# Summing products on TensorE instead of VectorE in a mixed recurrence and expert kernel on eight cores

## The chip, the cores and the metric

The kernel runs on all 8 cores of one Trainium2 chip. The metric is the device time of the slowest core in microseconds; the time before is the median of three runs. A core has TensorE (PE, with its weight loads as PEld), VectorE (DVE), ScalarE (ACT), GpSimd (POOL) and SyncE (SP), which issues nearly all DMAs. Each engine runs its own list of instructions in order and waits on semaphores for the others.

## The reference

One layer of a network on x of 4 x 1024 x 128: a gated recurrence over time (16 heads of width 8), then a mixture of 8 experts and one shared expert. Cut to what matters:

```python
for t in time:                     # per batch and head, S is 8 x 8
    Sa = S @ a_t
    S = S * exp(w_t) + outer(Sa, b_t) + outer(v_t, k_t)
    o_t = S @ r_t
normed = (o - mean(o)) * rsqrt(var(o) + GN_EPS) * gn_w + gn_b   # per head
x = x + ga * ((normed * g) @ W_o.T + b_o)
h = layernorm(x) * (1 + cb) + sb
logits = relu(h @ Wr1 + br1) @ Wr2 + br2        # two experts chosen of eight
out = silu(h @ Ws1 + bs1) @ Ws2 + bs2           # the shared expert
for e in range(8):
    out = out + weight_e * (silu(h @ We1[e] + be1[e]) @ We2[e] + be2[e])
x = x + gb * out
```

## The kernel before

Two cores share a batch. Every core goes through 8 tiles of 128 time steps: tiles 0 to 3 are the first half of the sequence, which it needs for the state alone, and tiles 4 to 7 are its own. Each tile's 128 steps are 16 chunks of 8.

Per tile there are these stages. The front projects x to a, b, w, k, v (and r, g for own tiles) on PE. A tree of three levels (l = 0, 1, 2) then joins steps to pairs, fours and eights: POOL multiplies (`pool_q`, L945 and L946), PE sums over a head (`pe_sq`), DVE forms rank products (`dve_rank`, L1161 and L1165) into `terms_kq`, POOL adds the decayed term to them (`pool_dkq`, L998), and DVE sums the 2, 3 or 5 terms into the new Q and K columns of `send` (`dve_kq`, L1193). Own tiles have the same tree for P (`pool_p`, `pe_sp`, `dve_rankp`, `dve_scores`, `dve_p`), whose scores also go into `o_terms`. SP then sends Q and K to `ops` in 8 DMAs (`sp_send`). From `ops` come the transition matrices M (a product of 8 terms for each element on DVE for tiles 0 to 4, L1212, on POOL for 5 to 7, L1025, then a sum of 9 terms on DVE, `dve_mr`, L1218) and the products v K (`pool_u`, L1033), whose 8 terms PE sums (`pe_u`) and ACT copies. M goes out in 8 more DMAs (`sp_send_m`) to `moves`.

The state walks through 16 chunks of each tile on DVE, 128 steps in all: a product (`dve_move`, L1232) and a sum (`dve_add`, L1239), each of which waits for the other. For own tiles POOL multiplies the states (`pool_s`, L1042), DVE sums to o (`dve_o`, L1253), and o passes the group norm (`pe_center` to `dve_gate`, with a reciprocal on DVE, L1260, and a square root on ACT, L843), the output projection, the layer norm (`act_ln2`, L847), and the router. Each of the 9 experts of a tile takes four matmuls (`pe_hidden`), four Silu on ACT (L877), four matmuls (`pe_down`) and one addition on DVE (`dve_expert`). All is in fp32; a matmul shows as two records on PE.

The order on each engine is written out as a table, PLAN: for every kind of step a list of numbers, one for each tile (or part). `steps(engine)` sorts an engine's steps by these numbers; nothing else of them is used. `pe_warm` puts single products of a zero matrix (`nothing`) into PE's list, 63 in all, behind the first 18 of `pe_warm0`. The three PSUM banks of the experts are 0, 3 and 2, and bank 2 holds the P sums of the tree (`ps_p`) before: so the third expert of tile 4 waits for tile 7's last P products.

```python
if n_ == 2:
    pe.wait_ge(ev("rank_p2"), OWN)
    pe.wait_ge(ev("gv2"), OWN)
```

## Time and profile before

| what | before |
|---|---|
| median of three runs (lowest to highest) | 222.39 us (222.21 to 222.65) |
| profiled execution, its own time | 221.5 us |
| span of its slowest core (core 6) | 219.8 us |
| spans of the eight cores | 217.3 to 219.8 us |
| PE busy, records | 183.8 us (84%), 1294 |
| DVE busy, instructions | 155.2 us (71%), 629 |
| ACT busy, instructions | 116.7 us (53%), 317 |
| POOL busy, instructions | 108.1 us (49%), 217 |

The busy shares are means over a span whose halves differ: DVE and POOL have most of their work before about 137 us, the experts on PE and ACT have theirs behind it. The times of single instructions overlap a little on an engine, so sums of mean durations come out over its busy time. All rows are of core 6.

### The profile page before, as it was taken

The numbers are of one execution on the slowest core, as the hardware profiler recorded it, in microseconds if no ns is written. First come the engines' busy times: TensorE is split into PE (matmuls) and PEld (weight loads), VectorE is DVE, ScalarE is ACT, GpSimd is POOL, SyncE is SP. The second block draws the span as 40 slices with busy tenths as digits, with TensorE's granted clock in tenths as the row PEclk, the third lists the DMA queues.
The fourth block names the chain that finished last, engine by engine and source line by source line (L and its number), as shares of the span: only waits on it lengthen the run. The fifth ranks groups of instructions, "written<-read, shape, count | busy, mean of one in ns | idle before, by whom it ended". The sixth has DMA issues, their size and how long they took to land. (4 is left out here: it accounts for less than half of the span.)

```text
span 219.8 us, 4570 instructions; the slowest of 8 cores (217.3 to 219.8 us)
## 1 busy us (share of the span) xinstructions
PE 183.8 (84%) x1294; PEld 163.0 (74%) x1294; DVE 155.2 (71%) x629; ACT 116.7 (53%) x317; POOL 108.1 (49%) x217
## 2 busy tenths in 40 slices
PE   1998999799956887866378298999999899999994
PEld 1997787678854676655168196799989899989993
DVE  7335454989778989898988969999899653415212
ACT  5588989474251070000000104689959978996662
POOL 6013777999698999989699323371101100000000
PEclk9999999999978996999857859999999999999999
DMA  5889424157437463156373241506000000000000
GB/s 115 235 362 305 151 71 125 36 137 205 128 89 190 111 166 83 42 164 178 88 205 107 55 136 49 147 23 170 4 12 0 3 0 12 6 0 12 3 0 12
DMA packets 21816, 21.62 MB, mean 98 GB/s; under 512 B 2720, under 2 KB 21152, under 8 KB 21536
## 3 DMA queue, kind: packets, MB, share of 16 engines
q1 hardware_dynamic: 21504, 21.21, 34.8%
q8 instruction: 10, 0.16, 0.3%
q10 hardware_dynamic: 288, 0.13, 0.3%
q14 instruction: 14, 0.11, 0.2%
HBM read 6.39 MB, written 0.26 MB: 30 GB/s over the span
## 5 line engine op out<-in xcount | busy, mean ns | idle before, releaser
L877 ACT ACTIVATE late<-bank,vec 128x128 f32<-128x128 f32 x144 | 40.7, 374 | 8.1 <-PE bank L562 7.7
L562 PE MATMUL bank<-mul,ones_hd 128*128 128x128 f32 (+2 forms) x72 | 28.0, 480 | 13.6 <-POOL mul L946 8.1
L562 PE MATMUL bank<-late,w 128*128 128x128 f32 x288 | 37.8, 279 | 1.8 <-DVE x_tok L1353 1.7
L562 PE MATMUL bank<-w,late 128*128 128x128 f32 x288 | 37.7, 279 | 0.4 <-ACT late L877 0.2
L562 PEld LDWEIGHTS bank<-late,w 128*128 128x128 f32 x288 | 34.4, 192 | 3.0 <-DVE x_tok L1353 1.7
L562 PEld LDWEIGHTS bank<-w,late 128*128 128x128 f32 x288 | 34.5, 192 | 1.2 <-ACT late L877 0.7
L562 PE MATMUL bank<-nothing 128*128 128x128 f32 x162 | 28.4, 335 | 4.5 <-DVE nothing L1081 4.5
L562 PEld LDWEIGHTS bank<-nothing 128*128 128x128 f32 x162 | 27.4, 251 | 5.9 <-DVE nothing L1081 4.5
L1239 DVE TENSOR_REDUCE bank<-terms 128x8 f32<-128x72 f32 x128 | 29.4, 230 | 1.6
L832 ACT ACTIVATE terms<-bank 128x128 f32<-128x128 f32 x8 | 3.2, 403 | 49.8 <-DVE bank L1239 45.4
L1232 DVE TENSOR_TENSOR terms<-bank,moves 128x64 f32<-128x64 f32 x128 | 27.8, 217 | 1.6
L562 PEld LDWEIGHTS bank<-mul,ones_hd 128*128 128x128 f32 x72 | 11.9, 207 | 20.2 <-POOL mul L946 13.0
L1042 POOL TENSOR_TENSOR o_terms<-state_own,moves 128x512 f32<-128x512 f32 x8 | 8.6, 1080 | 30.0 <-DVE state_own L1246 30.0
L1353 DVE SCALAR_TENSOR_TENSOR x_tok<-bank,rt_w,x_tok 128x128 f32<-128x128 f32 x28 | 9.8, 349 | 18.4 <-PE bank L562 18.2
L1033 POOL TENSOR_TENSOR u_terms<-v,ops 128x1024 f32<-128x1024 f32 x8 | 19.0, 2372 | 3.0 <-issue 2.0
L562 PE MATMUL bank<-u_terms,ident 128*128 128x128 f32 x128 | 17.3, 292 | 3.1 <-POOL u_terms L1033 3.0
L562 PE MATMUL bank<-h,w_prev 128*128 128x128 f32 x96 | 19.1, 280 | 0.8 <-DVE o_terms L1148 0.4
L562 PEld LDWEIGHTS bank<-u_terms,ident 128*128 128x128 f32 x128 | 16.1, 205 | 3.8 <-POOL u_terms L1033 3.7
L562 PE MATMUL bank<-h,w_cur 128*128 128x128 f32 x96 | 18.6, 275 | 0.0
L1165 DVE TENSOR_TENSOR terms_kq<-bank,send 128x128 f32<-128x128 f32 (+1 forms) x32 | 14.2, 477 | 5.7 <-PE bank L562 5.7
L562 PEld LDWEIGHTS bank<-h,w_prev 128*128 128x128 f32 x96 | 14.6, 192 | 1.9 <-issue 1.1
L945 POOL TENSOR_TENSOR mul<-send 128x64 f32<-128x64 f32 (+2 forms) x24 | 12.8, 532 | 5.1 <-DVE send L1193 2.9
(173 smaller groups left out, 336.9 us busy)
## 6 DMA issues: line engine op xcount, KB each, us to landing
ops<-send SPq DMA_DIRECT2D x64, 128.0 KB, 2.5
w<-in_w SPq DMA_DIRECT2D x2, 2304.0 KB, 13.3
moves<-send SPq DMA_DIRECT2D x32, 128.0 KB, 2.4
moves<-send SPq DMA_DIRECT2D x32, 64.0 KB, 2.1
x_tok<-in_x SPq DMA_DIRECT2D x2, 256.0 KB, 4.8
late<-in_w SPq DMA_DIRECT2D x2, 256.0 KB, 5.3
late<-in_wmod SPq DMA_DIRECT2D x1, 256.0 KB, 5.6
out<-x_tok SPq DMA_DIRECT2D x4, 64.0 KB, 1.6
```

Of the source, the lines that this page charges most:

```text
L562: return pe.matmul(out, lhs_t, rhs, start=start, stop=stop)
L832: act.activation(terms[t % 2][:, :, :, K], ps_u.rearrange("p (c k) -> p c k", k=K), ACT.Copy).then_inc(ev("u_ready"), 1)
L877: act.activation(hid[n_ % 2][:, m, :], ps_ffn[n_ % 3][:, m * N:(m + 1) * N], ACT.Silu, bias=vec[:, BE1 + part * HB + m:BE1 + part * HB + m ...
L945: pool.tensor_tensor(products(mul[l][:, 0, 0, :], t, l), over_s(q_r, l), over_o(b_l, l), ALU.mult).then_inc(ev(f"mul_q{l}"), 1)
L1033: pool.tensor_tensor(u_terms[:, :, :].rearrange("p l (c k) -> p c k l", k=K), vals, keys, ALU.mult).then_inc(ev("u_mul"), 1)
L1042: pool.tensor_tensor(to, state, pulled, ALU.mult).then_inc(ev("s_terms"), 1)
L1165: dve.tensor_tensor(to, products(score[:, part], t, l), over_o(by, l), ALU.mult).then_inc(ev(f"rank_kq{l}"), 1)
L1232: dve.tensor_tensor(terms[t % 2][:, part, :, 0:K], state, by, ALU.mult).then_inc(ev("moved"), 1)
L1239: dve.tensor_reduce(slot(n_ + 1), terms[t % 2][:, part, :, :], AX.X, ALU.add).then_inc(ev("state_ready"), 1)
L1353: dve.scalar_tensor_tensor(out=to, in0=y, scalar=rt_w[t % 2][:, part:part + 1], in1=to, op0=ALU.mult, op1=ALU.add).then_inc(ev("y_acc"), 1)
```

## The change

- K and Q sums of tiles 3 to 6 (`KQ_PE`): the sum of 2, 3 or 5 terms at each tree level leaves DVE. PE adds the terms by products with the identity (`pe_kq`), and ACT copies the result from PSUM into `send` (`act_kq`).
- M sums of tiles 2 to 6 (`M_PE`): the sum of 9 terms is 9 matmuls with the identity (`pe_ms`) and one ACT copy (`act_m`). The terms are read as `m_terms[:, :, i]`, at a step of 9 numbers. The sum lies in the same PSUM bank as the v K sum, and each waits for the other's copy.
- v K sums of tiles 5 to 7 leave PE: POOL folds 8 terms to 4, 2 and 1 (`pool_ua`).
- Roots of tiles 5 to 7: the group norm's takes 11 small DVE steps (`dve_groot`: a bit-level first guess and three Newton steps) instead of a reciprocal and ACT's Sqrt, the layer norm's 8 (`dve_lroot`).
- `dve_rank1` and `dve_rank2` go through their products in the order in which these lie (by their sums), in every tile.
- The 63 single products of `pe_warm` are no longer in the table, and the whole table is new. PE has 645 matmuls instead of 647.

```diff
-KQ_LATE = 0
+U_LATE = 5
...
+KQ_PE = (3, 4, 5, 6)
+M_PE = (2, 3, 4, 5, 6)
...
+ROOT_LATE = PRE + 1
+ROOT_BITS = 1597463007.0
+
+GN_STEPS = [12 if t >= ROOT_LATE else 2 for t in range(PRE, TILES)]
+LN2_STEPS = [12 if t >= ROOT_LATE else 5 for t in range(PRE, TILES)]
...
-    "pe_warm": [9.8983, 10.0967, 10.295, 10.4933, 10.6917, 15.088, 15.446, 15.804, 16.162, 19.55, 19.96, 30.28, 46.015, 54.4625, 55.165, 55.8675,
...
+    "pe_ms": [56.36, 65.99, 74.32, 93.43, 113.3],
...
+TILES_OF = {"pe_ms": M_PE, "act_m": M_PE, "dve_mr": [t for t in range(TILES) if t not in M_PE]}
+TILES_OF.update({f"{e}_kq{l}": KQ_PE for e in ("pe", "act") for l in range(LEVELS)})
+TILES_OF.update({f"dve_kq{l}": [t for t in range(TILES) if t not in KQ_PE] for l in range(LEVELS)})
+FIRST = {"dve_bcopy": 0, "dve_m": 0, "pe_u": 0, "act_u": 0, "dve_ginv": PRE, "dve_inv2": PRE, "act_ln2": PRE}
...
         bank = [ctx.enter_context(nc.psum_tensor(f"bank{i}", [128, 512], F32)) for i in range(8)]
         ps_u = bank[1][:, 0:N]
+        ps_m = bank[1][:, N:2 * N]
         ps_p = bank[2]
...
             flat = terms_kq[l][:, :, :, :].rearrange("p x n s -> p x (n s)")
-            if t < KQ_LATE:
+            if t in KQ_PE:
                 return flat.rearrange("p x (s n) -> p x s n", n=N // 2)
             return flat.rearrange("p x (n s) -> p x s n", n=N // 2)
 
         def products(ap, t, l):
 
-            if t < KQ_LATE:
+            if t in KQ_PE:
                 return ap.rearrange("p (s g o) -> p s g o", s=2 ** l, o=2 ** l)
-            return ap.rearrange("p (g o s) -> p s g o", o=2 ** l, s=2 ** l)
-
-        def over_s(ap, l):
-
-            g = N >> (l + 1)
-            return bc(ap.rearrange("p (x g) o -> p x g o", x=1), [128, 2 ** l, g, 2 ** l])
-
-        def over_o(ap, l):
-
-            return bc(ap.rearrange("p g (s x) -> p s g x", x=1), [128, 2 ** l, N >> (l + 1), 2 ** l])
+            return pairs(ap, l)
+
+        def rank_terms(t, l, x):
+
+            terms_ = terms_by_sum(t, l)[:, x, 0:2 ** l, :]
+            if t in KQ_PE:
+                return terms_.rearrange("p s (g o) -> p s g o", o=2 ** l)
+            return terms_.rearrange("p s (g o) -> p g o s", o=2 ** l)
+
+        def over_s(ap, t, l):
+
...
-                    wait(pe, "u_ready", t)
+                    bank_read()
                     for i in range(L):
                         last = mm(ps_u, ident[:, :], u_terms[:, i, :], start=i == 0, stop=i == L - 1)
                     last.then_inc(ev("u_summed"), 1)
                     summed = t + 1
+                if step == "pe_ms":
+                    m_multiplied(pe, t)
+                    pe.wait_ge(ev("m_diag"), t + 1)
+                    bank_read()
+                    for i in range(L + 1):
+                        last = mm(ps_m, ident[:, :], m_terms[:, :, i], start=i == 0, stop=i == L)
+                    last.then_inc(ev("m_sum"), 1)
+                    moved = t + 1
...
                     if step == f"act_kq{l}":
-                        act.wait_ge(ev(f"kq_sum{l}"), t + 1)
+                        act.wait_ge(ev(f"kq_sum{l}"), KQ_PE.index(t) + 1)
+
+                        wait(act, f"mul_p{l}", 2 * (own(t) + 1))
+                        if l > 0:
+                            wait(act, f"rank_p{l - 1}", own(t) + 1)
                         act.activation(right_q_left_k(t, l), ps_kq(t)[:, 0:N].rearrange("p (x g o) -> p x g o", x=2, o=2 ** l), ACT.Copy)\
                             .then_inc(ev(f"kq_new{l}"), 1)
+                if step == "act_m":
+                    act.wait_ge(ev("m_sum"), M_PE.index(t) + 1)
+                    if t >= SENDS:
+                        act.wait_ge(ev(f"m_sent{t % 2}"), 16 * K * ((t - SENDS) // 2 + 1))
+                    act.activation(region(t, M0), ps_m, ACT.Copy).then_inc(ev("m_ready"), 1)
...
+                    act.wait_ge(ev("gn_step"), sum(GN_STEPS[:own(t) + 1]))
                     wait(act, "gn_turned", own(t))
                     by_head = gn_inv[:, own(t), :].rearrange("p (h o) -> p h o", o=1)
-                    act.activation(gn_wide[:, :].rearrange("p (h k) -> p h k", k=K), bc(by_head, [128, HEADS, K]), ACT.Sqrt)\
-                        .then_inc(ev("gn_wide"), 1)
+                    wide = gn_wide[:, :].rearrange("p (h k) -> p h k", k=K)
+                    if t < ROOT_LATE:
+                        act.activation(wide, bc(by_head, [128, HEADS, K]), ACT.Sqrt, scale=float(K)).then_inc(ev("gn_wide"), 1)
+                    else:
+                        act.activation(wide, bc(by_head, [128, HEADS, K]), ACT.Copy, scale=K ** 0.5).then_inc(ev("gn_wide"), 1)
...
                 if step == "pool_u":
-                    wait(pool, "u_summed", t)
+                    if t <= U_LATE:
+                        wait(pool, "u_summed", t)
+                    else:
+                        wait(pool, "u_ready_late", t - U_LATE)
...
+                if step == "pool_ua":
+
+                    n_ = t - U_LATE
+                    if part == 0:
+                        pool.wait_ge(ev("u_mul"), t + 1)
+                        pool.tensor_tensor(u_terms[:, 0:4, :], u_terms[:, 0:4, :], u_terms[:, 4:8, :], ALU.add).then_inc(ev("u_fold"), 1)
+                    if part == 1:
+                        pool.wait_ge(ev("u_fold"), 2 * n_ + 1)
+                        pool.tensor_tensor(u_terms[:, 0:2, :], u_terms[:, 0:2, :], u_terms[:, 2:4, :], ALU.add).then_inc(ev("u_fold"), 1)
+                    if part == 2:
+                        pool.wait_ge(ev("u_fold"), 2 * n_ + 2)
+                        wait(pool, "state_ready", (t - 1) * C)
+                        left, right = [u_terms[:, i, :].rearrange("p (c k) -> p c k", k=K) for i in range(2)]
+                        pool.tensor_tensor(terms[t % 2][:, :, :, K], left, right, ALU.add).then_inc(ev("u_ready_late"), 1)
...
         def _(dve):
+            def root_seed(y, x):
+
+                return dve.tensor_scalar(y.bitcast(I32), x.bitcast(I32), -0.5, ROOT_BITS, ALU.mult, ALU.add)
...
-                            to = to[:, part, 0:h, :].rearrange("p s (g o) -> p s g o", o=h)
-                            dve.tensor_tensor(to, products(score[:, part], t, l), over_o(by, l), ALU.mult).then_inc(ev(f"rank_kq{l}"), 1)
+                            dve.tensor_tensor(rank_terms(t, l, part), products(score[:, part], t, l), over_o(by, t, l), ALU.mult).then_inc(ev(f"rank_kq{l}"), 1)
...
-                        dve.wait_ge(ev("u_ready"), t + 1)
+                        if t < U_LATE:
+                            dve.wait_ge(ev("u_ready"), t + 1)
+                        else:
+                            dve.wait_ge(ev("u_ready_late"), t - U_LATE + 1)
...
+
                     dve.wait_ge(ev("gn_var_mm"), m + 1)
-                    dve.tensor_scalar(gn_var[:, m, :], ps_var, 1.0 / K, GN_EPS, ALU.mult, ALU.add).then_inc(ev("gn_var"), 1)
+                    dve.tensor_scalar(gn_var[:, m, :], ps_var, K * GN_EPS, None, ALU.add).then_inc(ev("gn_step"), 1)
                 if step == "dve_ginv":
-                    dve.wait_ge(ev("gn_var"), m + 1)
-                    dve.reciprocal(gn_inv[:, m, :], gn_var[:, m, :]).then_inc(ev("gn_inv"), 1)
+                    dve.wait_ge(ev("gn_step"), sum(GN_STEPS[:m]) + 1)
+                    dve.reciprocal(gn_inv[:, m, :], gn_var[:, m, :]).then_inc(ev("gn_step"), 1)
+                if step == "dve_groot":
+                    dve.wait_ge(ev("gn_step"), sum(GN_STEPS[:m]) + part + 1)
+                    x, half, y, t1 = gn_var[:, m, :], gn_half[:, m, :], gn_inv[:, m, :], gn_tmp[:, m, :]
+                    if part == 0:
+                        root_seed(y, x).then_inc(ev("gn_step"), 1)
+                    elif part == 1:
+                        dve.tensor_scalar(half, x, -0.5, None, ALU.mult).then_inc(ev("gn_step"), 1)
+                    elif part % 3 == 2:
+                        dve.tensor_tensor(t1, y, half, ALU.mult).then_inc(ev("gn_step"), 1)
+                    elif part % 3 == 0:
+                        dve.tensor_tensor(t1, t1, y, ALU.mult).then_inc(ev("gn_step"), 1)
+                    else:
+                        dve.scalar_tensor_tensor(out=y, in0=t1, scalar=1.5, in1=y, op0=ALU.add, op1=ALU.mult).then_inc(ev("gn_step"), 1)
                 if step == "dve_gn":
```

How the table moves instructions, at three places. On DVE, around the M product of tile 4 (`ops0`), while the state goes through tile 2 or before; `send1`, `send2` are tiles 5 and 6. Before:

```order
L1165 TENSOR_TENSOR terms_kq1<-bank6,send1 128x2x64
L1239 TENSOR_REDUCE bank7<-terms0 128x8
L1212 TENSOR_TENSOR m_terms<-bank7,ops0 128x128x8
L1232 TENSOR_TENSOR terms0<-bank7,moves0 128x8x8
L1193 TENSOR_REDUCE send1<-terms_kq1 128x2x32x2
L1239 TENSOR_REDUCE bank7<-terms0 128x8
L1218 TENSOR_REDUCE send0<-m_terms 128x128
L1232 TENSOR_TENSOR terms0<-bank7,moves0 128x8x8
L1199 TENSOR_REDUCE send1<-terms_p1 128x32x2
L1239 TENSOR_REDUCE bank7<-terms0 128x8
```

After:

```order
L1317 TENSOR_TENSOR terms0<-bank7,moves0 128x8x8
L1327 TENSOR_REDUCE bank7<-terms0 128x8
L1297 TENSOR_TENSOR m_terms<-bank7,ops0 128x128x8
L1271 TENSOR_TENSOR o_terms1<-bank2,v 128x16x2x2 x2
L1257 TENSOR_TENSOR terms_p1<-bank2,send1 128x64x2
L1317 TENSOR_TENSOR terms0<-bank7,moves0 128x8x8
L1284 TENSOR_REDUCE send1<-terms_p1 128x32x2
L1327 TENSOR_REDUCE bank7<-terms0 128x8
L1210 TENSOR_SCALAR ab_floor0<-bank3 128x16
L1317 TENSOR_TENSOR terms0<-bank7,moves0 128x8x8
```

Between two steps of the state there stand small operations now; the Q and K sum of tile 5 and the M sum of tile 4 are gone from between them.

On PE, before the third expert of tile 4 (`bank2<-late,w1`); `mul2` are the products of tile 7's last tree level, `late` the inputs and hidden values of the experts. Before:

```order
L562 MATMUL bank2<-mul2,ones_hd 128x512
L562 MATMUL bank4<-ident,xn2 128x128
L562 MATMUL bank1<-nothing 128x128
L562 MATMUL bank4<-late,wr1 128x128
L562 MATMUL bank0<-late,w1 128x128 x4
L562 MATMUL bank4<-wr2,rt_h0 128x8
L562 MATMUL bank3<-late,w1 128x128 x4
L562 MATMUL bank2<-late,w1 128x128 x4
L562 MATMUL bank0<-w2,late 128x128 x4
```

After:

```order
L601 MATMUL bank0<-late,w1 128x128 x4
L601 MATMUL bank2<-mul1,ones_hd 128x256
L601 MATMUL bank4<-wr2,rt_h0 128x8
L601 MATMUL bank3<-late,w1 128x128 x4
L601 MATMUL bank0<-w2,late 128x128 x4
L601 MATMUL bank1<-m_terms,ident 128x128 x9
L601 MATMUL bank2<-mul2,ones_hd 128x512
L601 MATMUL bank4<-ident,rt_w0 128x128
L601 MATMUL bank6<-mul2,ones_hd 128x512
L601 MATMUL bank3<-w2,late 128x128 x4
L601 MATMUL bank4<-o,center 128x128
L601 MATMUL bank2<-late,w1 128x128 x4
```

The M sum of tile 6, tile 7's last two tree sums, the router's turn and the centering of tile 5 (`bank4<-o,center`) now stand between the second expert and the third, and two experts have finished their second half before it.

On POOL, around tile 4's state products (`o_terms0<-state_own0`). Before:

```order
L969 TENSOR_TENSOR send3<-send3,lam1 128x32x2
L1033 TENSOR_TENSOR u_terms<-v,ops0 128x128x8
L1025 TENSOR_TENSOR m_terms<-send2,ops0 128x128x8
L998 TENSOR_TENSOR terms_kq2<-send3,lam2 128x128
L945 TENSOR_TENSOR mul2<-send3 128x4x64
L946 TENSOR_TENSOR mul2<-send3 128x4x64
L1042 TENSOR_TENSOR o_terms0<-state_own0,moves0 128x8x8x8 x2
```

After:

```order
L1124 TENSOR_TENSOR o_terms0<-state_own0,moves0 128x8x8x8
L1101 TENSOR_TENSOR u_terms<-v,ops1 128x128x8
L1049 TENSOR_TENSOR lam2<-lam1 128x32
L1063 TENSOR_TENSOR terms_kq0<-send3,dec 128x128
L1107 TENSOR_TENSOR u_terms<-u_terms 128x512
L1049 TENSOR_TENSOR lam_chunk1<-lam2 128x16
L1110 TENSOR_TENSOR u_terms<-u_terms 128x256
L998 TENSOR_TENSOR send3<-r_rank,r_dec 128x128
L1115 TENSOR_TENSOR terms1<-u_terms 128x128
L1023 TENSOR_TENSOR mul0<-send3 128x64
L1024 TENSOR_TENSOR mul0<-send3 128x64
```

`u_terms` and `m_terms` of tile 6 (`ops0`, `send2`) and tile 7's tree (`send3`) were ahead of tile 4's state products. Now these come first, and the v K product of tile 5 with its three folds and tile 7's tree from its first P level on follow.

## Rows read from the trace of the kernel before

**Rows 1.** windows of 20 us; the columns stand in the first row

```profile
core 6: us, PE busy (x) PEld busy (x) DVE busy (x) ACT busy (x) POOL busy (x), PEclk, DMA share, GB/s
...
80.00:100.00 20.00, 14.90 (x78) 11.49 (x78) 18.33 (x82) 2.66 (x5) 18.82 (x42) 0.91 0.40 105
100.00:120.00 20.00, 13.79 (x68) 10.96 (x66) 17.32 (x70) 0.40 (x1) 18.08 (x28) 0.74 0.57 154
120.00:140.00 20.00, 14.59 (x77) 11.97 (x78) 17.80 (x71) 6.04 (x19) 5.75 (x9) 0.83 0.35 93
```

**Rows 2.** chain that ended last: start us, length us, what

```profile
197.44 16.78 PE bank L562 x148
...
217.50 0.29 DVE x_tok L1362
```

**Rows 3.** timeline of PE at tile 4's first experts: start us, length us, operation

```profile
136.46 2.03 PE L562 MATMUL bank<-late,w 128*128 128x128 f32 x16
```

**Rows 4.** windows before and behind the third expert's start

```profile
47.50:136.80 89.30, 66.79 (x371) 53.89 (x370) 77.99 (x306) 16.93 (x45) 71.15 (x133) 0.87 0.48 126
137.40:217.80 80.40, 76.77 (x642) 73.32 (x641) 49.27 (x226) 62.95 (x191) 10.05 (x7) 1.00 0.10 27
```

**Rows 5.** timeline of DVE, first state step and last part of tile 7's tree

```profile
47.54 0.22 DVE L1232 TENSOR_TENSOR terms<-bank,moves 128x64 f32<-128x64 f32 x1
...
136.71 0.41 DVE L1186 TENSOR_TENSOR o_terms<-bank,v 128x256 f32<-128x256 f32 x1
```

**Rows 6.** lines of DVE by form: busy us, mean ns | idle before

```profile
L1239 DVE TENSOR_REDUCE bank<-terms 128x8 f32<-128x72 f32 x128 | 29.4, 230 | 1.6
L1232 DVE TENSOR_TENSOR terms<-bank,moves 128x64 f32<-128x64 f32 x128 | 27.8, 217 | 1.6
L1218 DVE TENSOR_REDUCE send<-m_terms 128x128 f32<-128x1152 f32 x8 | 10.7, 1343 | 0.0
...
L1165 DVE TENSOR_TENSOR terms_kq<-bank,send 128x256 f32<-128x256 f32 x16 | 9.3, 627 | 1.9 <-PE bank L562 1.9
L1193 DVE TENSOR_REDUCE send<-terms_kq 128x128 f32<-128x640 f32 x8 | 6.5, 809 | 0.0
L1212 DVE TENSOR_TENSOR m_terms<-bank,ops 128x1024 f32<-128x1024 f32 x5 | 6.1, 1218 | 2.7 <-DMA ops<-send 1.6 <-issue 1.1
...
L1193 DVE TENSOR_REDUCE send<-terms_kq 128x128 f32<-128x384 f32 x8 | 4.4, 552 | 0.5 <-POOL mul L959 0.4
L1193 DVE TENSOR_REDUCE send<-terms_kq 128x128 f32<-128x256 f32 x8 | 3.3, 412 | 0.0
...
L1172 DVE TENSOR_TENSOR terms_p<-bank,send 128x256 f32<-128x256 f32 x4 | 1.7, 414 | 0.0
...
L1260 DVE RECIPROCAL gn_inv<-gn_var 128x16 f32<-128x16 f32 x4 | 1.0, 246 | 0.0
```

**Rows 7.** timeline of POOL around tile 4's state products

```profile
113.96 2.36 POOL L1033 TENSOR_TENSOR u_terms<-v,ops 128x1024 f32<-128x1024 f32 x1
...
120.35 1.07 POOL L1042 TENSOR_TENSOR o_terms<-state_own,moves 128x512 f32<-128x512 f32 x1
122.45 1.07 POOL L1042 TENSOR_TENSOR o_terms<-state_own,moves 128x512 f32<-128x512 f32 x1 [1.03 <-DVE state_own L1246]
...
130.64 0.31 POOL L1009 TENSOR_TENSOR terms_p<-send,lam 128x64 f32<-128x64 f32 x1 [6.74 <-issue]
...
131.50 0.64 POOL L959 TENSOR_TENSOR mul<-send 128x256 f32<-128x256 f32 x1
```

**Rows 8.** timeline of PE, a run of warming products

```profile
113.27 4.48 PE L562 MATMUL bank<-nothing 128*128 128x128 f32 x20
```

**Rows 9.** window with the last half clock before the experts

```profile
126.00:132.50 6.50, 6.43 (x28) 5.96 (x28) 4.65 (x26) 0.31 (x1) 1.72 (x4) 0.55 0.46 125
```

**Rows 10.** timeline of the SP queue, the first M transfer

```profile
40.98 5.02 SPq L552 DMA_DIRECT2D moves<-send  x8
```

**Rows 11.** lines of ACT between 137.4 and 217.8 us

```profile
L877 ACT ACT_TABLE_LOAD x6 | 7.7, 1283 | 0.1
```

319 lines of the change are left out of this document (181 added, 138 removed), and 98 rows, old and new, of the table PLAN.

## The prediction

> **What bounds the kernel now.** I read the windows of 20 us first, then the chain that ended last, then the order of work around the first expert. Up to about 120 us DVE is busy 17.3 to 18.3 us and POOL 18.1 to 18.8 us of each 20; PE has gaps, and part of its busy time is the warming products [rows 1]. The chain's last stretches are PE runs of expert matmuls, closed by one DVE addition that ends at 217.79 us [rows 2]. So there are two halves: the recurrence, bound by DVE and POOL together, and the experts, bound by PE.
>
> The hinge is the third expert of tile 4. It needs the PSUM bank that tile 7's last P sums use, so it can't start before tile 7's tree is read out. It starts at 137.44 us, halfway through a run of 16 records of which the second expert has the first eight [rows 3]; the last tree operation on DVE starts at 136.71 us [rows 5]. From there to the end are 80.35 us. PE is busy 76.8 of these, at the full clock throughout [rows 4]. I therefore forecast two numbers: when the third expert starts, and how long PE needs from there.
>
> **DVE up to the third expert.** Counted in the two orders from the first state step (47.54 us, [rows 5]) to tile 7's last scores. Out: 3 Q and K sums at 0.412, 4 at 0.552 and 5 at 0.809, together 7.5 us; 6 M sums at 1.343, 8.1 us; one M product, 1.2 us, which goes ahead of the stretch [rows 6]; two rank products at 0.627 and three smaller operations, 2.4 us. In, because tiles 5 to 7 are walked and routed earlier relative to the tree: 7 state steps at 0.217 + 0.230, 3.1 us; one o sum, 1.2 us (as large a walk as the M product); 15 small router steps, 2.9 us, priced below the 0.246 us of a reciprocal [rows 6]; a copy and an expert addition, 0.6 us. Net 11.4 us of durations go. The stretch's 306 instructions have 96.9 us of mean durations, but take 89.3 us [rows 4], since an independent instruction starts before the last one has ended; at that ratio, 0.92, the net is 10.4 us (9.4 to 11.4).
>
> The new walk of the rank products has no row. From below it is worth nothing; from above, 256 products of the P tree, which are read in the order in which they lie, take 0.414 us where the Q and K ones take 0.627 [rows 6]. For the 8 that are left in the stretch that is 1.7 us. I take 1.4, near the P row, since it is the same operation on the same sizes.
>
> Against that, 2.8 us of DVE work (product and sum of tile 1's M, two rank products, less a sum) now stand ahead of the first state step. DVE waits there for transfers some of the time; I charge half, 1.4 us, of 0 to 2.8. DVE alone puts the third expert at 137.44 - 10.4 - 1.4 + 1.4 = 127.0 us.
>
> **POOL up to the third expert.** The last P products of tile 7 end at 131.50 + 0.64 = 132.14 us, and POOL had waited 1.03 and 6.74 us for DVE shortly before [rows 7]. Those waits go if DVE is early, which gives 124.4 us. Out of what stands ahead of them: the v K product of tile 6, 2.36 us, two Q products of 0.64 us or a little more, two small ones, together 4.6 us. In: one state product, 1.07 us, and tile 5's three folds. Folds have no row: the first is of the size of a state product (1.07), the second of a tree product (0.64), the third between 0.3 and 0.64 [rows 7], 2.2 us in all (1.5 if an addition in place is cheaper, 4 if POOL pays what the eight-term product costs per element). The last P product then ends at 132.14 - 7.77 - 4.6 + 3.3 = 123.1 us. From it to the third expert were 137.44 - 132.14 = 5.3 us, of a sum over 512 columns, two DVE operations and handovers. POOL puts the third expert at 128.4 us: POOL, not DVE, becomes the bound.
>
> **What is added on the way.** An M sum on PE is 9 matmuls. Contiguous ones run at 16.78 / 74 = 0.227 us [rows 2], so 2.0 us, and an ACT copy of about 0.4 us (the one ACT operation of 100 to 120 us took 0.40, [rows 1]), against 1.34 us on DVE: 1.1 us later for each tile. At half clock 20 records of the warming run are 10 matmuls in 4.48 us, 0.448 each [rows 8], and the sum takes 4.0 us. M's 8 transfers follow, 5.02 us of issue, and the first state step started 47.54 - 40.98 = 6.6 us after the first was issued [rows 5, 10]. Nothing on DVE now hides this for tile 5, whose M product is on POOL; I charge 0.5 us of 0 to 3, since tile 7's tree fills DVE meanwhile. A Q and K level on PE (2, 3 or 5 matmuls, a copy, two handovers) is about 0.5 us later than on DVE; POOL's work for other tiles hides it, as POOL is 90% busy [rows 1], and if that cover fails 12 levels cost up to 6 us. The M sum of tile 6 stands on PE directly ahead of tile 7's last sums: 0.5 us of 0 to 4. The third expert: 128.4 + 1.0 = 129.4 us.
>
> M's terms are read at a step of nine numbers, and no row has a matmul with such an input. From below it costs what a contiguous one does, 0.227; the nearest row with a scattered read is the rank product, 0.627 against 0.414, 1.5 times, and 0.34 us a matmul would make an M sum 3.1 us; I leave my 0.5 as it is, because only tile 6's is ahead of something late. The Trainium skill speaks against this edit: its page "Advanced Engine Details and Errata", section "Memory Cachelines", says that SBUF gives its full rate only while accesses stay in one line of 16 bytes, with at least two hits on each, and a step of 36 bytes never does. By that rule each of the 45 matmuls of M is slower, by the contiguous row none is, and this trace can't decide between them.
>
> **From the third expert to the end.** In the order, 320 matmuls stood from there on, and 302 do now: the eight of tile 7's v K sum are POOL's, and ten expert, centering and turn matmuls are done before. Before, 320 x 0.227 = 72.6 us, and 7.7 us of small waits and the closing DVE steps. Now 302 x 0.227 = 68.6 us. Of the waits I take 7.0: six table loads of ACT at 1.283 us stand among the Silu [rows 11], and they go, with those of the roots; but DVE gets 38 Newton steps for tiles 5 and 6 beside the state and the expert additions, some 7.5 us, and PE can wait for a late tile 5 or 6 (5 to 11 us for this term). A Newton chain of 11 steps at about 0.2 us lasts as long as the reciprocal, table load and root that it replaces, so the norm's own delay doesn't change.
>
> End of the last DVE step: 129.4 + 68.6 + 7.0 = 205.0 us, against 217.8 us, 12.8 us less. The profiled execution took 221.5 us, so 208.7 us; the median of the runs was 0.9 us above it, so **209.6 us**.
>
> **Rivals.** *The clock stays down.* Without the 63 warming products PE is idle more between 100 and 130 us. Before, the granted clock was 0.74 of full in 100 to 120 us and 0.55 in 126 to 132.5 us even with them, and full behind that [rows 1, 9]. If the experts start at 1.2 GHz, their first 6 to 7 us of stretch cost 3 more, and tile 7's sums and the M sums ahead, at twice the time, another 3 to 4: 6.5 us, 216 us. For it: the trace shows drops wherever PE was sparse. Against: 85 new matmuls are spread over the same stretch, as many as leave it.
>
> *The experts wait for tile 5 or 6.* State steps that wait for M's transfers in each of tiles 5, 6 and 7, with Newton steps between them, would hold PE at a centering product, which stands in its list ahead of experts. Two such waits of 2 to 3 us are 5 us: 214.5 us. For it: these centerings now stand close behind the state. Against: DVE has 11 us less to do by then.
>
> *PE becomes the bound of the recurrence, and it is slower.* In the 89.3 us before the third expert PE was busy 66.8 [rows 4]. Warming products out and sums in, it has about 4 us more to do in 8 us less, so some 10 us are free. An M matmul at x us takes 45 (x - 0.227) more. The sum of free time and gain, 23 us, is used up at 0.74 us a matmul, 3.3 times the contiguous one; at 0.8 us the kernel takes about 225 us. For it: the scattered read, at half clock as well. Against: the scattered read on DVE costs 1.5 times, not 3.
>
> *The hinge doesn't move.* If tile 7's tree, pushed behind tile 4's work, ends as late as before, only the 18 matmuls go, 4.1 us: 218.3 us.
>
> **Chances.** The forecast with its own range of 205.5 to 213: 0.68. Clock 0.10, waits for a late tile 0.09, hinge 0.03, slower 0.05; quicker than 205.5, where waits vanish: 0.05. A difference under 0.2% can't be told from none in this kernel; of the forecast's and rivals' edges I give it 0.01, so faster 0.94, same 0.01, slower 0.05. The range that leaves out 2 in 10: 205 to 217 us, which takes in the clock and late-tile cases.
>
> **What would show it.** The third expert (the first run into bank 2 with expert weights) at 128 to 131 us; POOL with no wait over 2 us between 60 us and tile 7's last P product, and that product's end near 123; M sums of 2.0 to 3.1 us on PE; PE's 302 matmuls in 74 to 77 us behind the hinge; no root table loads behind tile 4. The prediction is wrong if the clock column shows half clock inside the experts, if PE waits over 3 us in all for centering, or if the M sum's matmuls take over 0.45 us.

## The result and the profile after

The changed kernel is faster: its ratio to the kernel before is 0.9703 (95% interval 0.9665 to 0.9741), which with 222.3 us before makes 215.7 us. Its median over all executions, 218.9 us, includes two in which the cores of a die ran at a lower clock than the rest; the ratio leaves such executions out. The forecast was 209.6 us with a range of 205 to 217: the direction and the range held, but the gain is 6.6 us where 12.8 were forecast. The profiled execution took 216.27 us, with a span of 214.5 us.

The windows of 20 us of core 0, its slowest core (the columns stand in the first row; they answer to [rows 1]):

```profile
core 0: us, PE busy (x) PEld busy (x) DVE busy (x) ACT busy (x) POOL busy (x), PEclk, DMA share, GB/s
...
80.00:100.00 20.00, 17.64 (x111) 15.28 (x109) 16.61 (x79) 6.87 (x19) 14.38 (x32) 0.91 0.51 133
100.00:120.00 20.00, 12.77 (x53) 9.67 (x54) 16.49 (x70) 3.83 (x10) 18.60 (x31) 0.80 0.39 106
120.00:140.00 20.00, 20.00 (x120) 18.25 (x121) 15.19 (x68) 8.75 (x29) 13.51 (x17) 0.86 0.24 64
```

TensorE has moved up between 80 and 100 us, and from 120 us on it is never idle, where before it had 14.6 us of work in those 20. VectorE is down from 18.3 and 17.3 us. So the work did move; the start of the third expert followed by 3.5 us and not by the 8.0 us of the forecast. The timeline of TensorE on the same core (start us, length us, operation):

```profile
123.79 0.44 PE L601 MATMUL bank<-wr,rt_h 128*128 128x8 f32 x2
124.08 1.93 PE L601 MATMUL bank<-late,w 128*128 128x128 f32 x8
125.85 1.06 PE L601 MATMUL bank<-w,late 128*128 128x128 f32 x8
126.74 4.31 PE L601 MATMUL bank<-m_terms,ident 128*128 128x128 f32 x18
130.87 1.04 PE L601 MATMUL bank<-mul,ones_hd 128*128 128x512 f32 x2
...
133.98 1.13 PE L601 MATMUL bank<-late,w 128*128 128x128 f32 x8
```

The last row is the third expert: 133.98 us (before 137.44, forecast 129.4). Ahead of it the M sum of tile 6 takes 4.31 us, 0.48 us for each of its nine matmuls, and tile 7's last P sum waits behind it. GpSimd had ended that sum's second product at 125.40 + 0.69 = 126.09 us:

```profile
125.40 0.69 POOL L1024 TENSOR_TENSOR mul<-send 128x256 f32<-128x256 f32 x1
```

The forecast had 123.1 us there. So of the 4.6 us by which the third expert is late, 3.0 lie ahead of this product and 1.6 behind it: 7.9 us from its end to the third expert, where the forecast had 6.3. Two more rows of the same core show half clock ahead of the third expert and what stands behind it; they answer to [rows 4] and [rows 9]:

```profile
114.00:126.00 12.00, 8.72 (x36) 7.38 (x35) 8.27 (x45) 3.57 (x9) 10.65 (x20) 0.57 0.32 87
...
134.00:212.30 78.30, 72.49 (x605) 69.99 (x604) 53.78 (x249) 44.07 (x163) 13.81 (x13) 0.98 0.15 41
```

The first row, at 0.57 of full clock, was at the lower of the two levels (1.2 of 2.4 GHz) nearly throughout. Behind the hinge TensorE is busy 72.5 us in 78.3 (x605 counts records, two to a matmul). The last VectorE step ends at 212.57 us. The account against the forecast of 205.0 us: the third expert 4.6 us late, the part behind it 78.6 instead of 75.6 us, 3.0 more; together 7.6 us, as the profiled execution (216.27 against 208.7 us) has it.

What TensorE waited for behind 134 us (line waited for: us in total, times, longest us):

```profile
PE bank L601 <- DVE xn L1404: 2.7, 2, 2.4
PE bank L601 <- ACT gn_wide L909: 1.4, 2, 0.8
```

The wait of 2.4 us is for one VectorE instruction, tile 5's normalising step. Here it is, from the timeline of VectorE, and GpSimd's operations of those microseconds under it:

```profile
147.68 2.22 DVE L1404 TENSOR_SCALAR xn<-late,ln_mv,ln_rstd 128x128 f32<-128x128 f32 x1
149.82 1.34 DVE L1303 TENSOR_REDUCE send<-m_terms 128x128 f32<-128x1152 f32 x1
...
147.48 2.34 POOL L1101 TENSOR_TENSOR u_terms<-v,ops 128x1024 f32<-128x1024 f32 x1
149.90 1.27 POOL L1107 TENSOR_TENSOR u_terms<-u_terms 128x512 f32<-128x512 f32 x1
```

The same step takes 0.34 us for the other tiles. It starts while GpSimd multiplies v and K of tile 7 and ends just as that product ends. It was so on all eight cores. The router steps of tile 4 (0.55 us instead of 0.23, at 126.17 and 126.77 us) and a Newton step of tile 6 (1.05 instead of 0.17 us, beside a state product) show the same. Sums do not: VectorE's sum of M's terms, the second row, takes 1.34 us beside GpSimd's first fold, as it did before (1.343 us in [rows 6]), with both its ends in SBUF.

The cores differ: the third expert starts between 129.37 us (core 2) and 135.24 us (core 6), and the span is 208.2 us on core 2 and 214.5 us on core 0. That core 2 has the 129.4 us of the forecast is luck: its last P product ended at 121.89 us, 1.2 earlier than forecast, and 7.5 us passed behind it, 1.2 more than forecast. And the kernel's time is that of the slowest core.

Part of that spread is made early. Between 22 and 28 us seven of the eight cores have a stretch at half clock that core 2 has not, and they take their first state step later (core 0's row, then core 2's, of each kind):

```profile
22.00:28.00 6.00, 5.05 (x29) 4.70 (x28) 2.27 (x8) 4.07 (x10) 5.18 (x13) 0.72 0.95 330
22.00:28.00 6.00, 5.83 (x44) 5.26 (x45) 3.86 (x12) 5.09 (x14) 5.53 (x15) 1.00 0.74 231
...
49.82 0.21 DVE L1317 TENSOR_TENSOR terms<-bank,moves 128x64 f32<-128x64 f32 x1
47.21 0.21 DVE L1317 TENSOR_TENSOR terms<-bank,moves 128x64 f32<-128x64 f32 x1
```

In the kernel before no core has such a stretch, and the first state step comes at 46.3 to 47.7 us. The variants of the changed kernel below are all alike up to there. In their profiled executions and the two of the changed kernel, the first state step comes at 46.8 to 47.6 us on the 20 cores without the stretch and at 48.6 to 50.8 us on the 68 with it. So two variants can differ by 1 to 2 us at the third expert through this alone, and where they do it is said.

### The profile page after: what moved, and what is told of

It reads as the page before. It is cut to its first block, busy times and chain, and to the rows that moved or that the text cites. A ratio compares the mean times of both kernels' runs of the same rounds, so it can differ in the third digit from the quotient of the medians.

```text
span 214.5 us, 4611 instructions; the slowest of 8 cores (208.2 to 214.5 us)
## 1 busy us (share of the span) xinstructions
PE 186.5 (87%) x1290; PEld 169.7 (79%) x1290; DVE 154.1 (72%) x663; ACT 104.2 (49%) x316; POOL 113.8 (53%) x226
## 4 chain that ended last, share of the span: by engine, by line
PE 23%; DVE 19%; issue 5%; ACT 3%; SPq 2%; DMA 1%; POOL 0%; DVEq 0%; ACTq 0%
PE bank L601 23%; DVE bank L1327 3%; DVE terms L1317 3%; SPq L591 2%; ACT late L942 1%; DVE xn L1404 1%; DVE o L1341 1%; DMA moves<-send 1%; DVE x_tok L1469 1%; DVE ln_tmp L1396 1%; DVE ln_rstd L1398 1%; DVE gn_inv L1362 1%; DVE late L1375 1%; DVE ln_stats L1378 0%; DVE rt_w L1458 0%
## 5 line engine op out<-in xcount | busy, mean ns | idle before, releaser
L601 PE MATMUL bank<-late,w 128*128 128x128 f32 x288 | 38.9, 286 | 0.3 <-DVE x_tok L1466 0.3
L601 PEld LDWEIGHTS bank<-late,w 128*128 128x128 f32 x288 | 36.2, 200 | 0.8 <-DVE x_tok L1466 0.6
L601 PE MATMUL bank<-mul,ones_hd 128*128 128x128 f32 (+2 forms) x72 | 26.2, 464 | 2.0 <-POOL mul L1011 1.3
L601 PE MATMUL bank<-m_terms,ident 128*128 128x128 f32 x90 | 21.9, 412 | 3.6 <-DVE m_terms L1297 3.6
L601 PEld LDWEIGHTS bank<-m_terms,ident 128*128 128x128 f32 x90 | 19.1, 244 | 5.3 <-DVE m_terms L1297 4.1
L601 PEld LDWEIGHTS bank<-mul,ones_hd 128*128 128x128 f32 x72 | 13.1, 215 | 6.3 <-POOL mul L1011 2.2
L1010 POOL TENSOR_TENSOR mul<-send 128x64 f32<-128x64 f32 (+2 forms) x24 | 12.2, 507 | 9.1 <-DVE send L1224 5.6
L601 PEld LDWEIGHTS bank<-h,w_cur 128*128 128x128 f32 x96 | 15.3, 201 | 0.0
L1250 DVE TENSOR_TENSOR terms_kq<-bank,send 128x128 f32<-128x128 f32 (+1 forms) x32 | 10.4, 351 | 3.4 <-PE bank L601 3.3
L884 ACT ACTIVATE send<-bank 128x128 f32<-128x128 f32 x12 | 3.4, 285 | 18.3 <-PE bank L601 14.7
L1011 POOL TENSOR_TENSOR mul<-send 128x64 f32<-128x64 f32 (+2 forms) x24 | 12.2, 506 | 0.0
## 6 DMA issues: line engine op xcount, KB each, us to landing
ops<-send SPq DMA_DIRECT2D x64, 128.0 KB, 2.5
moves<-send SPq DMA_DIRECT2D x32, 128.0 KB, 2.4
```

The costliest lines, as they stand in the source:

```text
L601: return pe.matmul(out, lhs_t, rhs, start=start, stop=stop)
L884: act.activation(right_q_left_k(t, l), ps_kq(t)[:, 0:N].rearrange("p (x g o) -> p x g o", x=2, o=2 ** l), ACT.Copy)\
L1010: pool.tensor_tensor(products(mul[l][:, 0, 0, :], t, l), over_s(q_r, t, l), over_o(b_l, t, l), ALU.mult).then_inc(ev(f"mul_q{l}"), 1)
L1011: pool.tensor_tensor(products(mul[l][:, 0, 1, :], t, l), over_s(k_l, t, l), over_o(q_r, t, l), ALU.mult).then_inc(ev(f"mul_q{l}"), 1)
L1250: dve.tensor_tensor(rank_terms(t, l, part), products(score[:, part], t, l), over_o(by, t, l), ALU.mult).then_inc(ev(f"rank_kq{l}"), 1)
```

## The experiments

Every run was timed in five rounds against the kernel before. Ratios are to the kernel before, with 95% intervals; the chip or its hour differs between the groups of four, so a difference of under 0.5% between groups says little. The changed kernel was timed in the first group (0.972); the intervals of three variants (0.962, 0.963 and 0.9611) still touch its own at 0.966 to 0.968, so their gains of about 1% are likely and not certain.

**The changed kernel again.**

> The changed kernel itself once more, on the same chip and in the same rounds as the three variants behind it, so that they can be compared. Both theories: ratio to the kernel before 0.966 to 0.974, as in the first timing; core 0 or 6 slowest; 18 M records (9 matmuls) in about 4.35 us at full clock, 0.487 us a matmul; the third expert of tile 4 between 129 and 135 us by core.

Measured: 0.972 (0.966 to 0.978). The third expert started at 131.3 to 135.3 us by core. It repeats the first result.

**M's terms laid term by term.** The view of `m_terms` becomes, for the tiles of M_PE:

```diff
+        def m_view(t):
+            flat = m_terms[:, :, :].rearrange("p n s -> p (n s)")
+            if t in M_PE:
+                return flat.rearrange("p (s n) -> p n s", n=N)
+            return flat.rearrange("p (n s) -> p n s", n=N)
...
-                        last = mm(ps_m, ident[:, :], m_terms[:, :, i], start=i == 0, stop=i == L)
+                        last = mm(ps_m, ident[:, :], m_view(t)[:, :, i], start=i == 0, stop=i == L)
```

The products of VectorE and GpSimd write through the same view.

> The changed kernel with M's nine terms of tiles 2 to 6 laid one term behind the other (term outermost), so that TensorE reads each term's 128 numbers side by side; the product writes them at a step of 128 numbers, as v K's products are written already. Nothing else changes. Theory A (the step of nine numbers makes each M matmul 0.487 instead of 0.227 us, and TensorE, busy without a break from 119.8 us to the third expert, is what sets it): M sums take 2.0 us, the third expert comes 2.0 to 3.5 us earlier, ratio to the changed kernel 0.984 to 0.991. Rival B (the M matmul is slow for another reason, such as the moving data being written just before, or the sums wait for GpSimd and VectorE anyway): M sums stay above 4 us, or they take 2.0 us and the third expert moves less than 1 us; ratio 0.997 or more. Rival C: writing at a step of 128 numbers makes VectorE's M product slower than 1.22 us and eats the gain.

Measured: 0.972 (0.9662 to 0.9779), no difference to the changed kernel beside it. The timeline of TensorE on core 7 (its slowest):

```profile
125.97 2.17 PE L607 MATMUL bank<-m_terms,ident 128*128 128x128 f32 x18
...
129.65 0.49 PE L607 MATMUL bank<-ident,rt_w 128*128 128x128 f32 x2 [0.65 <-DVE rt_w L1464]
...
132.93 0.49 PE L607 MATMUL bank<-o,center 128*128 128x128 f32 x2 [1.04 <-DVE o L1347]
133.35 1.13 PE L607 MATMUL bank<-late,w 128*128 128x128 f32 x8
```

The step of nine numbers is what made the sum slow: 2.17 us instead of 4.31. But the third expert still starts at 133.35 us on this core, since TensorE now waits 0.65 and 1.04 us for VectorE ahead of it. VectorE and TensorE had been nearly level. Rival C is true too: VectorE's product, which now writes at a step of 128 numbers, takes 1.91 us for tiles 2 to 4 and 1.21 for tile 0, laid as before:

```profile
37.13 1.21 DVE L1303 TENSOR_TENSOR m_terms<-bank,ops 128x1024 f32<-128x1024 f32 x1
...
61.02 1.91 DVE L1303 TENSOR_TENSOR m_terms<-bank,ops 128x1024 f32<-128x1024 f32 x1 [1.72 <-issue]
```

GpSimd's product costs the same either way (2.36 us). Over the cores the third expert came 1.6 us earlier on average (131.6 against 133.2 us in the run beside it), the slowest core 2 us (133.35 against 135.32), and nothing of that shows in the time. Of the 1.6 us 1.0 was there at the first state step (48.5 against 49.5 us on average; three cores of this execution have no half clock at 22 to 28 us), so 0.6 us is left for the short sums, less what VectorE's slower products took.

**GpSimd's products of tile 7 earlier.**

```diff
-    "pool_m": [91.01, 110.4, 130.51],
+    "pool_m": [91.01, 110.4, 126],
-    "pool_u": [35.8, 45.48, 58.26, 63.95, 73.24, 99.94, 118.7, 133.2],
+    "pool_u": [35.8, 45.48, 58.26, 63.95, 73.24, 99.94, 118.7, 127],
```

> The changed kernel with GpSimd's M product and v K product of tile 7 moved ahead of tile 6's first state product in GpSimd's order (GpSimd idles 7.6 us just there). In the changed kernel tile 5's normalising step on VectorE, 0.34 us elsewhere, starts at 147.68 and ends at 149.90 us, with GpSimd's v K product from 147.48 to 149.82; TensorE waits 2.4 us for it and then runs at half clock for about 3 us. Theory A (a VectorE operation of this form, one tensor from and to SBUF with two scalars, stands still while GpSimd works on a tensor): the step takes 0.34 us again, TensorE's wait at tile 5's turn goes, the half clock behind it too, 2 to 3.5 us less, ratio to the changed kernel 0.984 to 0.991. Rival B (the step waits for something else that the records don't show, such as its own Newton chain): it stays at 2.2 us and the time is within 0.3%.

Measured: 0.962 (0.9562 to 0.9678). The direction is as theory A said, but the step still takes 1.1 to 1.8 us. The product moved ahead in GpSimd's order waits there for a transfer (6.5 us for the M product in front of it on core 0), so the v K product starts only 0.8 us ahead of VectorE's step instead of coming long before it. Core 0, VectorE's step and GpSimd's product:

```profile
144.99 1.64 DVE L1404 TENSOR_SCALAR xn<-late,ln_mv,ln_rstd 128x128 f32<-128x128 f32 x1
...
144.19 2.36 POOL L1101 TENSOR_TENSOR u_terms<-v,ops 128x1024 f32<-128x1024 f32 x1
```

On every core the step ends 0.07 to 0.09 us behind the end of that product, however much of it was left when the step started (lengths of 1.09 to 1.76 us). That fits theory A well and left the part that memory plays to be shown. From the third expert to the last matmul there are 73.9 to 75.4 us by core instead of 75.3 to 77.6.

**Warming products back.** 35 of them at 6, 6, 7 and 16, as `pe_warm` entries in the table.

> The changed kernel with 35 warming products back on TensorE: 6, 6 and 7 where it waits 1.7 to 2.2 us ahead of the M sums of tiles 2 and 4 and tile 7's turn, and 16 in tile 4's norm and router chain, where it waits 0.5 to 1.0 us six times (112 to 120 us). Theory A (the idle stretches bring the clock down, and at half clock 114 to 126 us of the changed kernel lose some 3 us ahead of the third expert): the granted clock there is 1.0, the third expert comes 2 to 3 us earlier, ratio to the changed kernel 0.985 to 0.992, and the spread between cores shrinks. Rival B (the clock falls whatever the engine does there, as it fell in the kernel before with 63 warming products): clock as before, and the products push the router chain back by up to 16 x 0.227 = 3.6 us; ratio 1.0 to 1.016.

Measured: 0.963 (0.9585 to 0.9675), against 0.972 in the same rounds. Windows of TensorE of core 3 of this run; under them the same windows of core 0 of the changed kernel (us, length, PE busy, clock, DMA share, GB/s):

```profile
80.00:100.00 20.00, 19.75 (x134) 1.00 0.53 143
100.00:120.00 20.00, 16.15 (x93) 0.91 0.39 105
120.00:130.00 10.00, 9.64 (x56) 1.00 0.02 4
```

```profile
100.00:120.00 20.00, 12.77 (x53) 0.80 0.39 106
120.00:130.00 10.00, 10.00 (x47) 0.71 0.00 0
```

The half clock in 114 to 126 us is gone, and the mean clock of the cores is 0.976 to 0.984, where it was 0.928 to 0.952 in the changed kernel beside it. The third expert came 1.3 us earlier on average (131.9 us), not 2 to 3: TensorE now waits about 1.0 us for tile 5's o sum on every core, the same wait as with the short M sum. So the forecast's rival, the clock that stays down, was at work; what these products gave back is near 1% of the time and not the 6.5 us that I gave it. The products stand behind 50 us, though, and the half clock at 22 to 28 us is on all eight cores of this execution too, with the first state step at 49.1 to 50.1 us. No run here put products ahead of it.

**Operands in PSUM.**

```diff
+        def x2_of(m):
+            return x2[:, m, :] if m < ROOT_LATE - PRE else bank[5][:, (m - 1) * 128:m * 128]
...
-                    x, half, y, t1 = gn_var[:, m, :], gn_half[:, m, :], gn_inv[:, m, :], gn_tmp[:, m, :]
+                    x, half, y, t1 = gn_var[:, m, :], bank[5][:, 384 + HEADS * m:384 + HEADS * (m + 1)], gn_inv[:, m, :], bank[5][:, 448 + HEADS * m:448 + HEADS * (m + 1)]
...
-                    dve.tensor_scalar(xn2[:, m, :], x2[:, m, :], ln2_mv[:, m, 0:1], ln2_rstd[:, one], ALU.subtract, ALU.mult)\
+                    dve.tensor_scalar(xn2[:, m, :], x2_of(m), ln2_mv[:, m, 0:1], ln2_rstd[:, one], ALU.subtract, ALU.mult)\
```

> The changed kernel; for tiles 5 to 7 the input of the normalising step (x2), and half and the temporary of the group norm's Newton chain, lie in a PSUM bank that is free by then instead of in SBUF; order and arithmetic unchanged. In the changed kernel tile 5's step (0.34 us elsewhere) takes 2.22 us beside GpSimd's v K product, and one Newton step of tile 6 takes 1.05 us beside GpSimd's state product. Theory A (a VectorE operation whose operands all lie in SBUF stands still while GpSimd works on a tensor; one that takes an operand from PSUM doesn't): both take 0.35 and 0.17 us with GpSimd's order unchanged, TensorE's wait at tile 5's turn falls from 2.4 to about 0.5 us and the one at tile 6's norm turn (0.85 us) goes, some cores lose a stretch of half clock behind it; ratio to the changed kernel 0.982 to 0.990, so 0.953 to 0.963 to the kernel before. Rival B (they wait for something else): unchanged lengths, 0.970 to 0.974.

Measured: 0.9501 (0.9441 to 0.956), some 211.3 us: this edit of a few operands comes out 2.2% under the changed kernel (0.9501 against 0.972), more than I expected of it. VectorE's timeline on core 5, its slowest, and GpSimd's beside it:

```profile
146.23 0.41 DVE L1407 TENSOR_SCALAR xn<-bank,ln_mv,ln_rstd 128x128 f32<-128x128 f32 x1
...
146.03 2.37 POOL L1104 TENSOR_TENSOR u_terms<-v,ops 128x1024 f32<-128x1024 f32 x1
```

```profile
133.00:206.70 73.70, 71.44 (x606) 68.72 (x604) 51.61 (x247) 44.48 (x163) 14.36 (x14) 1.00 0.16 43
```

The step stands in the middle of the same GpSimd product and takes 0.41 us, on all eight cores; the steps of tiles 6 and 7 take 0.40 and 0.41. The held Newton step of tile 6 takes 0.17 us again. Theory A holds for these two kinds of step: with one operand in PSUM the instruction is not held. For sums it is too wide, as the M sum above shows. From the third expert to the last expert matmul TensorE's idle time falls to 1.9 us from 5.1 (core 5 here, of which the last row shows the window, and core 0 of the changed kernel), and the clock is full there on all eight cores, where cores 0, 3 and 4 of the changed kernel had a stretch at half clock behind the long wait. The third expert, which this edit doesn't touch, came at 129.1 to 133.1 us by core, also earlier than in the run of the changed kernel (131.3 to 135.3), by 2.4 us on average. Of these, 1.5 us were there at the first state step (48.0 against 49.5 us on average), as five cores of this execution have no half clock at 22 to 28 us; that part of the 2.2% need not belong to the edit. The part behind the third expert is shorter by 2.9 us on average (73.3 against 76.1 us to the last matmul).

**M sums back on VectorE** (M_PE empty, `pe_ms` and `act_m` out, `dve_mr` at the same times of the table).

> The changed kernel with the M sums of tiles 2 to 6 back on VectorE (one sum of 1.34 us each, at the place in its order where TensorE's sum stood in time), everything else as changed. Theory A (that part of the change paid: VectorE loses 6.7 us of work and is full from 124 us to the third expert): third expert 1.3 to 3 us later, ratio to the kernel before 0.978 to 0.986. Rival B (it did not pay: each M sum takes TensorE 4.35 us, and tile 6's stands 126.7 to 131.1 us directly ahead of tile 7's last P sum, which was ready to start at 126.2 us): without it tile 7's last sums start 3 to 4 us earlier, and M reaches its queue 3 us earlier for every tile; ratio 0.955 to 0.970.

Measured: 0.9813 (0.975 to 0.9876), theory A. My reason for it was only half of it. Two windows of its core 7, with columns as in the last windows of TensorE alone, and a row of TensorE's timeline:

```profile
80.00:100.00 20.00, 14.80 (x75) 0.74 0.51 139
...
120.00:130.00 10.00, 7.89 (x30) 0.51 0.18 51
```

```profile
135.39 0.49 PE L599 MATMUL bank<-ident,rt_w 128*128 128x128 f32 x2 [3.23 <-DVE rt_w L1456]
```

TensorE waits 3.2 us for VectorE ahead of the third expert, which starts at 132.5 to 139.3 us. And without the M sums TensorE is at half clock some 1.7 times as long: mean clocks are 0.898 to 0.919 instead of 0.936 to 0.952. The M sums, slow as they are, keep TensorE at work where the warming products used to.

**The kernel before without warming products** (the `pe_warm` entries out).

> The kernel before without its 63 warming products, nothing else changed. Theory A (they hold the clock up and are worth their place): more stretches at half clock between 47 and 137 us, third expert 1 to 4 us later, ratio 1.005 to 1.018. Rival B (VectorE and GpSimd set that part, and the products bring nothing, or stand ahead of sums at half clock): within 0.3%, or faster by up to 0.8%. The experts behind the third are the same in both: 80.3 us.

Measured: 1.0237 (1.0181 to 1.0294), slower than theory A had it at the most. The clock of core 7 is 0.74, 0.66 and 0.74 in the windows of 20 us from 60 to 120, and 0.50 in 130 to 140 us:

```profile
80.00:100.00 20.00, 12.76 (x48) 0.66 0.30 81
...
130.00:140.00 10.00, 5.92 (x14) 0.50 0.29 82
```

The third expert starts at 139.5 to 144.2 us instead of 134.9 to 137.4, while the first state step is hardly later (46.6 to 48.1 us). So 63 products that compute nothing were worth 5 us in the kernel before, and the change, which takes them out, had to earn that back by sums that do TensorE's warming on the way.

**VectorE's order ahead of the hinge.** M's terms of tiles 5 and 6 alone are laid term by term, and

```diff
-    "dve_o": [96.58, 100.2, 116.7, 118.89, 134.45, 140.85, 153.04, 154.92],
+    "dve_o": [96.58, 100.2, 116.7, 120.1, 134.45, 140.85, 153.04, 154.92],
-    "pe_center": [101.48, 120.4, 142.33, 160.42],
+    "pe_center": [101.48, 120.7, 142.33, 160.42],
```

> The changed kernel with M's terms of tiles 5 and 6 laid term by term (their products are GpSimd's, which pays nothing for it), and tile 5's second o sum (1.21 us of VectorE) put behind tile 7's last scores instead of ahead of them, with its centering matmul behind the third expert. In the run with all M terms laid so, TensorE waited 1.04 us for that o sum, and VectorE was full for 9 us before it. Theory A (with the M sum short, VectorE's order ahead of the last scores sets the third expert): it comes 1.5 to 3.5 us earlier than in the changed kernel; ratio to the kernel before 0.957 to 0.965. Rival B (the later o sum holds tile 5's norm, and TensorE waits there for what it gained): third expert earlier, but time as changed, 0.968 to 0.972.

Measured: 0.9611 (0.9543 to 0.9679). The third expert starts at 126.0 to 132.8 us, 129.6 us on average, 3.6 us earlier than in the changed kernel, of which 1.1 were there at the first state step. Some 0.8 us of it is given back behind (76.3 to 77.9 us to the last matmul, 77.0 on average, against 76.2): tile 5's centering is later. Theory A holds, with a part of B.

**The walk alone.** The kernel before with the rank products (and GpSimd's Q products) walked along their sums:

```diff
-                            to = to[:, part, 0:h, :].rearrange("p s (g o) -> p s g o", o=h)
+                            to = to[:, part, 0:h, :].rearrange("p s (g o) -> p g o s", o=h)
```

> The kernel before with only the walk of the Q and K rank products and of GpSimd's Q products changed (sum index innermost, as the changed kernel has it for tiles not summed on TensorE). Theory A (VectorE sets the third expert together with GpSimd): the products of 256 take 0.41 instead of 0.63 us, those of 128 about 0.28, some 12 of them stand between the first state step and the third expert: 1.5 to 3 us earlier there, nothing behind; ratio 0.987 to 0.993. Rival B (TensorE at half clock and GpSimd hold tile 7's tree anyway): the products get shorter and the third expert moves less than 0.5 us, ratio 0.998 to 1.001.

Measured: 0.991 (0.9886 to 0.9934), 2.0 us. By form:

```profile
L1164 DVE TENSOR_TENSOR terms_kq<-bank,send 128x256 f32<-128x256 f32 x16 | 6.4, 418 | 3.4 <-PE bank L561 3.4
```

627 ns became 418 ([rows 6]). The third expert came 1.3 us earlier on average (135.3 against 136.6 us).

**Roots on ScalarE again** for tiles 5 to 7 of the changed kernel (ROOT_LATE = TILES).

> The changed kernel with the roots of tiles 5 to 7 back on ScalarE (reciprocals on VectorE, square root tables loaded among the Silu), the Newton steps gone. Theory A (the table loads, 1.28 us each and two per root with the load back, stand in the norm chains and hold Silu): TensorE waits for the norm turns and hidden activations of tiles 5 to 7, 1 to 4 us later behind the third expert, ratio to the kernel before 0.976 to 0.990. Rival B (the 57 Newton steps on VectorE, one of them held 1.05 us beside GpSimd, cost as much): 0.966 to 0.975.

Measured: 0.9939 (0.991 to 0.9968). Behind the third expert of core 1:

```profile
133.30:218.00 84.70, 75.15 (x606) 72.03 (x604) 45.81 (x198) 59.98 (x178) 14.32 (x14) 0.96 0.14 37
```

and what TensorE waited for there:

```profile
PE bank L597 <- ACT late L938: 5.3, 6, 1.6
PE bank L597 <- DVE xn L1400: 1.7, 2, 1.2
PE bank L597 <- ACT gn_wide L903: 1.4, 3, 1.1
```

Theory A, and more than it said: TensorE waits six times for Silu, and 84.7 us stand where 78.3 did. In the kernel before the same twelve table loads cost TensorE next to nothing; its longest wait there was 0.7 us. That order had been laid around them. The changed one is laid for a ScalarE without them. So 2.2% is what the Newton steps are worth in this order, and not what table loads cost as such. (The two runs compared are of different chips.)

**All of it together, without and with warming products.**

> The changed kernel with what has paid so far together: x2 and the Newton temporaries of tiles 5 to 7 in PSUM, M's terms of tiles 5 and 6 laid term by term, tile 5's second o sum behind tile 7's last scores and its centering behind the third expert, GpSimd's M and v K products of tile 7 ahead of tile 6's first state product. Theory A (the parts act at different places, so they add up): third expert as in the run with only the order changed (126 to 132.8 us by core), 73.5 us from it to the last expert matmul as in the run with PSUM; ratio 0.938 to 0.948. Rival B (the slowest core is set by stretches of half clock ahead of the third expert, which none of this removes): 0.947 to 0.955.

> The same with 35 warming products at the places of the earlier run. Theory A (half clock between 114 and 126 us, found in every core without them, goes; with the o sum moved, VectorE no longer pins the third expert at the place where the warmed run stood): third expert 129 to 131 us on all cores, spread between cores under 2.5 us, ratio 0.932 to 0.944. Rival B (the products delay tile 4's norm and router chain by what the clock gives): as the run without them or 0.3% above.

Measured: 0.9543 (0.951 to 0.9576) without and 0.9491 (0.9462 to 0.952) with 35 warming products, some 211.0 us. The first is in rival B's range, the second in neither. The parts did not add up: the version with PSUM operands alone (0.9501) is within the interval of the better one. The earlier third expert (128.0 to 131.5 us without warming) is spent on a new wait, TensorE at tile 5's experts for an expert addition of VectorE (core 4):

```profile
149.28 0.94 PE L610 MATMUL bank<-late,w 128*128 128x128 f32 x6 [0.62 <-DVE x_tok L1478]
```

This wait of 0.6 to 1.0 us is found on seven of the eight cores. In the warmed version the mean clock is 0.982 to 0.992, and yet the third expert starts no earlier than 129.0 to 132.2 us, TensorE waiting 1.8 us for the router's weights. All eight cores have half clock at 22 to 28 us again and take the first state step at 48.7 to 50.7 us, some 1.5 us later on average than in the run without warming; from there on both take 81 us to the third expert. What VectorE has to do by then decides the rest.

## Why the prediction was right, and where not

The time fell within the range, but not by the sum behind the forecast: little more than half of the gain came, and two of the prediction's own signs of being wrong did too. The M sum's matmuls took 0.48 us, over its 0.45, and three cores had half clock inside the experts.

**Counting VectorE's instructions** held up as a count: between the first state step and the third expert they have 85.5 us of durations on core 0, 12.5 less than before, where 11.4 and 1.7 for the walk were forecast. (The prediction's 96.9 us for the 306 instructions of before should read 97.9, which moves nothing.) VectorE is busy 69.9 us of that stretch instead of 78.6. But the stretch itself shrank from 89.9 to 84.2 us, half of the 11.8 that VectorE alone would have given, and on core 0 it began 2.3 us later than before. The walk was priced at 1.4 us of 0 to 1.7, and the products took 417 ns for 627, as P's did in [rows 6]; alone, the walk brought the third expert 1.3 us forward. The folds took 1.27, 0.73 and 0.46 us, 2.46 in all for an estimate of 2.2. GpSimd's two long waits of [rows 7] did go; on core 0 none over 2 us is left up to tile 7's last P product.

**"GpSimd becomes the bound"** was the wrong engine. Its last P product ended at 126.09 us instead of 123.1. Of these 3.0 us, 2.3 were there at the first state step (49.82 against 47.54 us), which goes with the half clock at 22 to 28 us; the sum for GpSimd had left that step where it was. The rest lies in the chain through the engines, on which TensorE has long steps at half clock: 0.57 of full clock from 114 to 126 us. With that clock up the third expert came 1.3 us earlier on average. I had the clock as a rival of 0.10 and priced it at 6.5 us; it was no alternative but a part of nearly every core's time, some 2.3 us early and 1.3 us late. The 1.3 us were shown by putting products back; the 2.3 rest on comparing cores with and without the early stretch, as no run took it away by an edit. What the 63 warming products were worth, 5 us in the kernel before, stands nowhere in the forecast's own sum: there their going cost nothing.

**"I leave my 0.5 as it is, because only tile 6's is ahead of something late"** is the step that failed on size. The M sum took 4.31 us for 2.0 expected (2.0 to 3.1), by the step of nine numbers, as the run with the terms laid one behind the other shows (2.17 us). And exactly tile 6's stood ahead of tile 7's last P sum, whose products were ready at 126.1 us and which started at 130.87. The sum took 2.3 us more than expected, and 0.5 had been charged for it, of "0 to 4": 7.9 us passed from the last P product to the third expert, where 6.3 were forecast and 5.3 had been before. The long sum was in part covered by VectorE, nearly level with it: taken away alone it gave 0.6 us at the third expert and nothing in the time; with VectorE's order changed too it gave 2.5. Here the rule cited in the prediction was right and the contiguous row wrong: the Trainium skill's page "Advanced Engine Details and Errata", section "Memory Cachelines", has a penalty for accesses that fall in a different line each time, and a step of 36 bytes is such a case. This chip's price for it is 0.48 against 0.24 us a matmul of 128 columns.

**Behind the third expert** 302 matmuls had the 72.5 us of busy time that 320 had in 76.8, in proportion (0.240 us each). In the prediction's own split, with 68.6 us for the matmuls, the 7.0 us of waits came out as 10.0, within its 5 to 11. Only the term was mis-sized, and for another cause than named: the list of what could make TensorE wait named late state steps, and what came was an instruction of VectorE held up by GpSimd, 2.4 us with tile 5 and 0.85 with tile 6, and on three cores half clock behind it. With the operands in PSUM this part measured 72.7 to 73.8 us to the last matmul, and 74.3 with VectorE's closing steps on the slowest core, below the 75.6 forecast. The trace of before had a hint that I passed over, tile 4's same step beside GpSimd's state product (VectorE's row, then GpSimd's):

```profile
133.18 0.76 DVE L1288 TENSOR_SCALAR xn<-late,ln_mv,ln_rstd 128x128 f32<-128x128 f32 x1
...
132.78 1.08 POOL L1042 TENSOR_TENSOR o_terms<-state_own,moves 128x512 f32<-128x512 f32 x1 [0.21 <-DVE state_own L1246]
```

It took 0.76 us where tiles 5 to 7 took 0.34, and ends as the product ends.

**The root of the norms.** "The norm's own delay doesn't change" was right as far as it goes, but I priced the table loads that go, net of the Newton steps, at 0.7 us. Left in the changed order they cost 4.9 us (0.9939 against 0.972).

**The rivals.** The one that is slower needed 0.74 us for an M matmul; it took 0.48, and TensorE was full only in the last 14 us ahead of the third expert. The hinge did move. No centering waited for late states for long (0.6 us at most in the changed kernel).

Where the gain comes from: the walk is 0.9% by itself, the Newton steps 2.2% in this order and the M sums on TensorE 0.9%, together more than the 2.8 to 3.0% of the whole. (The interval of the run with M sums on VectorE and that of the changed kernel overlap by 0.3%, so its 0.9% is the least certain of the three.) The rest of the change (Q and K sums on TensorE, v K sums on GpSimd, new order, no warming) was not taken apart, and by this sum it is worth nothing or a little less, if parts measured one at a time may be added at all; the products taken out are a loss that it carries.

## What to carry over

When work is moved onto an engine with free time, look at how its operands lie for that engine, and at what stands directly behind it in the queue at the one place where everyone is late; the mean load tells neither. Warming products have a price of their own, to be measured by taking them out of the kernel before; and look at the clock from the first microseconds on, core by core, before an edit is credited with what it did not touch. When GpSimd gets long tensor operations, look beside them, in every tile, for VectorE instructions that scale, convert or combine elements with all operands in SBUF (sums were not held here), and give one operand a place in PSUM if a bank is free.

## What the hardware did that I had not expected

A VectorE instruction of one tensor and two scalars, all in SBUF, ended with GpSimd's running product: 2.22 us for 0.34, 1.09 to 1.76 us where less of the product was left, and 0.41 us in the midst of the same product once its input was in PSUM. The Trainium skill's page "Advanced Engine Details and Errata", section "VectorE Performance Modes", says that GpSimd shares VectorE's second SBUF port and that the two block each other in the modes that use both ports; the rows of this step agree. The Newton steps on one number a partition were not held (0.20 us at 146.88 us, beside GpSimd's M product of 145.18 to 147.53 us), nor were the sums.

The M sum read at a step of nine numbers took nearly the same at both clocks. Tile 5's on core 2, at half clock throughout, took 4.49 us; tile 6's, at full clock, 4.31 us. TensorE's timeline, and the window with its clock:

```profile
98.08 4.49 PE L601 MATMUL bank<-m_terms,ident 128*128 128x128 f32 x18
```

```profile
98.10:102.60 4.50, 4.50 (x20) 4.50 (x20) 4.02 (x17) 0.00 (x0) 4.07 (x7) 0.50 0.00 2
```

Laid side by side it took 4.21 us at half clock (tile 4, core 0 of that run) and 2.17 us at full clock:

```profile
82.69 4.21 PE L607 MATMUL bank<-m_terms,ident 128*128 128x128 f32 x18 [2.50 <-DVE m_terms L1303]
```

```profile
82.70:86.90 4.20, 4.20 (x19) 4.20 (x20) 3.85 (x21) 0.31 (x1) 3.91 (x8) 0.50 0.24 58
```

So at full clock the scattered read set the pace and not the array, and the better layout halves the sum where the clock is up and saves little where it is down.
